# A selective-scan block with a quantized feed-forward: x loaded first, x1 by column halves, more low parts on VectorE, new orders

### What is the reference?

```python
h = x * rsqrt(mean(x * x) + EPS) * norm_w
proj = h @ in_proj_w.T                      # gate 8192, hid 8192, B 1024, C 1024, dt 128
hBC = silu(causal_conv(hid_B_C, conv_w, conv_b))     # 4 taps
dt = softplus(dt + dt_bias)
Y = (C B^T * decay) (hid * dt) + D * hid    # in chunks of 128 tokens, 128 heads of 64
yg = Y * silu(gate)
y = yg * rsqrt(mean(yg * yg per group) + EPS) * gnorm_w
x1 = LN(x + x + y @ out_proj_w.T)
gate, up, down = (w - zeros) * scales       # int 0..15, groups of 128
out = LN(x1 + (silu(x1 @ gate) * (x1 @ up)) @ down)
```

### Which lines change?

Chunks 2 and 3 of x are loaded ahead of weight unit 0, all four chunks are squared, normed and transposed before the products with unit 0, and the fillers there go from 98 matmuls to 48. For the last group, `project_out` writes two half-width banks; sum, statistics, norm, transposition, high part and low part of x1 are made half by half. The low parts of feed-forward units 13, 15, 17 and 19 move from GpSimd to VectorE. `ffn_lo(6)` moves from before to after x1. On all engines the orders of the calls of the eight groups are permuted (about 1,700 lines of such calls are left out here).

```diff
--- before.py
+++ after.py
@@ -77,7 +77,7 @@
 
 RAW = raw_order()
 RAW_AT = {x: r for r, x in enumerate(RAW)}
-LO_ON_DVE = [f in (6, 8, 10, 12, 14, 16, 18, 20) for f in range(NFU)]
+LO_ON_DVE = [f in (6, 8, 10, 12, 13, 14, 15, 16, 17, 18, 19, 20) for f in range(NFU)]
 BESIDE = [f for f in range(NFU) if f not in ON_RING]
 WITH_SUMS = list(range(11, NFU))
 QG = D // P
...
     def scale_bank(f, half):
 
+        if f == WITH_SUMS[0]:
+            return bL[1 - half]
         return (bB if half else bL[1]) if f in WITH_SUMS else bP[half]
+
+    def x1_bank(half):
+
+        return (bA if half else bB)[:, 0:D // 2]
 
     with nc.Block() as block:
...
             load_x(0)
             load_norm()
             load_x(1)
-            load_unit(0)
             load_x(2)
             load_x(3)
+            load_unit(0)
             load_unit(1)
             load_conv()
...
                 pe.wait_ge(S["act_yh"], 2 * g + u // 2 + 1)
                 pe.wait_ge(S["dve_yl"], 2 * g + u // 2 + 1)
-                for j in range(2):
+                for half in range(2 if g == G - 1 else 0):
+                    for j in range(2):
+                        k = 2 * u + j
+                        kp, ws = slice(k * P, (k + 1) * P), slice(j * D + half * D // 2, j * D + (half + 1) * D // 2)
+                        mm = three(x1_bank(half), yhl[:, 0, kp], yhl[:, 1, kp], wr[:, 0, m % RS, ws], wr[:, 1, m % RS, ws],
+                                   first=(k == 0), last=(k == NB - 1))
+                    if u == NO - 1 and half == 0:
+                        mm.then_inc(S["pe_out"], 1)
+                for j in range(2 if g < G - 1 else 0):
                     k = 2 * u + j
                     kp, ws = slice(k * P, (k + 1) * P), slice(j * D, (j + 1) * D)
...
                     elif f == WITH_SUMS[0]:
                         pe.wait_ge(S["dve_yg"], 2 * G)
-                        pe.wait_ge(S["dve_acc"], G)
                     else:
                         pe.wait_ge(S["dve_dqh"], n - 1)
+                        if f == WITH_SUMS[1]:
+                            pe.wait_ge(S["dve_x1"], 2)
                     pe.matmul(scale_bank(f, half)[:, :], pick_unit[:, unit_row(f), :], scales[:, half * HALF:(half + 1) * HALF],
                               start=True, stop=True).then_inc(S["pe_sc"], 1)
 
             def x1_transposed():
 
-                pe.wait_ge(S["dve_x1"], 1)
-                for k in range(KD):
-                    mm = pe.transpose(bT_[0][:, k * P:(k + 1) * P], acc[:, k * P:(k + 1) * P], ident[:, :])
-                mm.then_inc(S["pe_x1T"], 1)
+                for half in range(2):
+                    pe.wait_ge(S["dve_x1"], half + 1)
+                    for k in range(2):
+                        ks = slice((2 * half + k) * P, (2 * half + k + 1) * P)
+                        mm = pe.transpose(bT_[half][:, k * P:(k + 1) * P], acc[:, ks], ident[:, :])
+                    mm.then_inc(S["pe_x1T"], 1)
 
...
             def gate_up_high():
 
                 pe.wait_ge(S["dve_dqh"], 2 * (WITH_SUMS[0] - NE))
-                pe.wait_ge(S["act_x1"], 1)
                 for f, u, w, o in gate_up_blocks():
                     if u == 0:
                         ffn_ready(FFN_UNITS.index(("gu", 0, f)))
                     for k in range(KD):
+                        if f == u == 0 and k % 2 == 0:
+                            pe.wait_ge(S["act_x1"], k // 2 + 1)
                         ws, ks = slice((u * KD + k) * P, (u * KD + k + 1) * P), slice(k * P, (k + 1) * P)
                         pe.matmul(o, w[:, 0, ws], x1T[:, 0, ks], start=(f == u == k == 0), stop=False)
                         pe.matmul(o, w[:, 1, ws], x1T[:, 0, ks], start=False, stop=False)
 
             def gate_up_low():
 
-                pe.wait_ge(S["dve_x1l"], 1)
+                pe.wait_ge(S["dve_x1l"], 2)
                 for f, u, w, o in gate_up_blocks():
                     for k in range(KD):
                         ws, ks = slice((u * KD + k) * P, (u * KD + k + 1) * P), slice(k * P, (k + 1) * P)
...
                 pe.wait_ge(S["act_hh"], d + 1)
                 pe.wait_ge(S["dve_hl"], d + 1)
+                if d == 0:
+                    pe.wait_ge(S["dve_dqh"], 2 * (WITH_SUMS[0] - NE + 1))
                 for f in range(2):
                     for part in range(2):
...
             def x1_sums():
 
-                pe.wait_ge(S["act_x1"], 1)
-                pe.wait_ge(S["dve_x1l"], 1)
+                pe.wait_ge(S["act_x1"], 2)
+                pe.wait_ge(S["dve_x1l"], 2)
                 pe.wait_ge(S["pool_pick"], 2)
...
             g5, g6, g7 = G - 3, G - 2, G - 1
             keep_going(banks[3], 24)
             norm_rows()
-            keep_going(banks[3], 16)
+            keep_going(banks[3], 14)
             x_channels(0)
-            keep_going(banks[3], 6)
+            keep_going(banks[3], 5)
             x_channels(1)
-            keep_going(banks[3], 30)
+            x_channels(2)
+            keep_going(banks[3], 5)
+            x_channels(3)
             first_hi(0)
             first_hi(1)
-            keep_going(banks[3], 14)
+            first_hi(2)
+            first_hi(3)
             first_lo(0)
             first_lo(1)
-            x_channels(2)
-            first_hi(2)
             first_lo(2)
-            x_channels(3)
-            keep_going(banks[3], 8)
-            first_hi(3)
+            steps(0)
             first_lo(3)
-            steps(0)
             steps(1)
             item(0, 2)
             steps(2)
...
             scale_rows(11)
             keep_going(bT_[1], 30)
             x1_transposed()
-            keep_going(bT_[1], 10)
+            keep_going(bB, 10)
             gate_up_high()
             x1_sums()
-            scale_rows(12)
             gate_up_low()
             gate_up(1)
+            scale_rows(12)
             gate_up(2)
             scale_rows(13)
             scale_rows(14)
@@ -1207,15 +1225,15 @@
             scale_rows(15)
             down(1)
             scale_rows(16)
+            down(2)
             scale_rows(17)
             gate_up(3)
             scale_rows(18)
             gate_up(4)
+            gate_up(5)
             scale_rows(19)
-            down(2)
+            down(3)
             scale_rows(20)
-            gate_up(5)
-            down(3)
             gate_up(6)
             down(4)
             down(5)
...
             def x1_hi():
-                act.wait_ge(S["pe_x1T"], 1)
-                act.activation(x1T[:, 0, :], bT_[0][:, :], ACT.Copy).then_inc(S["act_x1"], 1)
+                for half in range(2):
+                    act.wait_ge(S["pe_x1T"], half + 1)
+                    act.activation(x1T[:, 0, half * D // 2:(half + 1) * D // 2], bT_[half][:, 0:D // 2], ACT.Copy).then_inc(S["act_x1"], 1)
 
...
             square_x(0)
+            mv_rows(0)
             square_x(1)
-            h_hi(0)
-            h_hi(1)
-            split_unit(0)
             square_x(2)
             square_x(3)
+            h_hi(0)
+            split_unit(0)
+            h_hi(1)
             h_hi(2)
-            split_unit(1)
             w_dt_hi()
...
                 dve.wait_ge(S["pool_r"], g + 1)
                 if g > 0:
                     dve.wait_ge(S["dve_acc"], g)
-                to = bA[:, :] if g == G - 1 else acc[:, :]
-                dve.scalar_tensor_tensor(out=to, in0=bB[:, :], scalar=rs[:, g:g + 1], in1=acc[:, :], op0=ALU.mult, op1=ALU.add
+                dve.scalar_tensor_tensor(out=acc[:, :], in0=bB[:, :], scalar=rs[:, g:g + 1], in1=acc[:, :], op0=ALU.mult, op1=ALU.add
                                          ).then_inc(S["dve_acc"], 1)
...
 
-            def layernorm(v, to, done, normed, r):
-
-                dve.bn_stats(stat[:, 0:6], v).then_inc(done, 1)
-                dve.wait_ge(done, 1)
-                dve.bn_aggr(mvar[:, :], stat[:, 0:6]).then_inc(done, 1)
-                dve.wait_ge(done, 2)
-                dve.tensor_scalar(rstd[:, :], mvar[:, 1:2], EPS, None, ALU.add).then_inc(done, 1)
-                dve.wait_ge(r, 1)
-                dve.tensor_scalar(to, v, mvar[:, 0:1], rstd[:, 0:1], ALU.subtract, ALU.mult).then_inc(normed, 1)
+            def x1_summed():
+
+                dve.wait_ge(S["pool_r"], G)
+                dve.wait_ge(S["dve_acc"], G - 1)
+                for half in range(2):
+                    dve.wait_ge(S["pe_out"], NO * G + half)
+                    v = x1_bank(half)
+                    dve.scalar_tensor_tensor(out=v, in0=v, scalar=rs[:, G - 1:G], in1=acc[:, half * D // 2:(half + 1) * D // 2],
+                                             op0=ALU.mult, op1=ALU.add).then_inc(S["dve_acc"], 1)
+                    dve.wait_ge(S["dve_acc"], G + half)
+                    dve.bn_stats(stat[:, 6 * half:6 * half + 6], v).then_inc(S["dve_ln1"], 1)
 
             def x1_normed():
-                dve.wait_ge(S["dve_acc"], G)
-                layernorm(bA[:, :], acc[:, :], S["dve_ln1"], S["dve_x1"], S["pool_r1"])
```

(365 more changed lines are left out.)

897 lines of the change are left out of this document (411 added, 486 removed).

### Where does the old version spend its time?

One profiled execution on the slowest core, in us unless ns is written; L12 is line 12 of the kernel. 1 busy time (PEld: TensorE's weight loads), 2 busy tenths in 40 slices (PEclk: granted clock), 3 DMA queues, 4 the chain that ended last, 5 costly groups with the idle time before them and its releaser, 6 DMA issues.

```text
span 447.3 us, 9136 instructions; the slowest of 8 cores (446.0 to 447.3 us)
## 1 busy us (share of the span) xinstructions
PE 432.6 (97%) x3163; PEld 251.8 (56%) x3163; DVE 365.1 (82%) x626; ACT 372.8 (83%) x600; POOL 378.5 (85%) x285
## 2 busy tenths in 40 slices
PE   8899999999999999999999999999999999899994
PEld 7854554455555555555555555555555555557683
DVE  3479987889879986997879768985988999987773
ACT  3699999899898899899998999989889899835340
POOL 4658858897999979999999999998999999994450
PEclk9999999999999999999999999999999999999999
DMA  8766853762629318646444675454545354138100
GB/s 202 230 188 164 197 189 103 236 205 78 210 99 297 117 55 252 220 118 213 145 141 113 192 236 189 154 190 134 197 143 171 121 172 147 51 107 317 48 16 24
DMA packets 24382, 71.35 MB, mean 160 GB/s; under 512 B 6020, under 2 KB 7086, under 8 KB 24338
## 3 DMA queue, kind: packets, MB, share of 16 engines
q1 hardware_dynamic: 24338, 70.78, 50.6%
HBM read 70.09 MB, written 0.67 MB: 158 GB/s over the span
## 4 chain that ended last, share of the span: by engine, by line
PE 81%; POOL 5%; DVE 5%; issue 4%; ACT 2%; DMA 1%; POOLq 0%; DVEq 0%; SPq 0%; ACTq 0%
PE bank L492 22%; PE bank L494 22%; PE bank L493 22%; PE bank L644 5%; POOL wr L2826 2%; PE bank L488 1%; DVE hid L1997 1%; POOL x L2842 1%; PE bank L693 1%; PE bank L619 1%; PE bank L772 1%; POOL hid L2913 1%; DVE btmp L1997 1%; DMA nw<-norm_w 1%; POOL x2f L2913 1%
## 5 line engine op out<-in xcount | busy, mean ns | idle before, releaser
L2826 POOL TENSOR_TENSOR wr<-wst,wr 128x1024 bf16<-128x1024 f32 x104 | 220.5, 2137 | 19.3 <-ACT wr L1232 19.3
L1997 DVE SCALAR_TENSOR_TENSOR hid<-bank,cparam,hid 128x511 f32<-128x511 f32 (+2 forms) x192 | 141.3, 744 | 30.8 <-ACT hid L1261 28.3
L1232 ACT ACTIVATE wr<-wst 128x1024 bf16<-128x1024 f32 x104 | 107.8, 1051 | 4.1 <-PE bank L494 4.1
L492 PE MATMUL bank<-hT,wr 128*128 128x512 bf16 (+1 forms) x304 | 108.9, 363 | 0.4 <-DVE hid L1997 0.3
L493 PE MATMUL bank<-hT,wr 128*128 128x512 bf16 (+1 forms) x304 | 109.0, 362 | 0.0
L494 PE MATMUL bank<-hT,wr 128*128 128x512 bf16 (+1 forms) x304 | 108.9, 362 | 0.0
L2842 POOL TENSOR_TENSOR x<-x2f,x 128x512 bf16<-128x512 f32 x48 | 58.5, 1222 | 7.6 <-ACT x L1333 7.5
L1261 ACT ACTIVATE hid<-bank,cparam 128x512 f32<-128x512 f32 x64 | 49.5, 774 | 11.4 <-PE bank L494 10.4
L494 PEld LDWEIGHTS bank<-hT,wr 128*128 128x128 bf16 x304 | 29.7, 98 | 32.1
L492 PEld LDWEIGHTS bank<-hT,wr 128*128 128x128 bf16 x304 | 29.7, 98 | 32.0 <-DVE hid L1997 2.3
L493 PEld LDWEIGHTS bank<-hT,wr 128*128 128x128 bf16 x304 | 29.8, 98 | 29.2
(11 more groups left out here) (294 smaller groups left out, 958.2 us busy)
## 6 DMA issues: line engine op xcount, KB each, us to landing
wst<-w_in SPq DMA_DIRECT2D x72, 512.0 KB, 4.3
wst<-w_out SPq DMA_DIRECT2D x32, 512.0 KB, 4.4
fst<-wgu SPq DMA_DIRECT2D x8, 512.0 KB, 6.7
wst<-wgu SPq DMA_DIRECT2D x6, 512.0 KB, 4.1
fw<-sgu SPq DMA_DIRECT2D x4, 512.0 KB, 8.2
wst<-wdn SPq DMA_DIRECT2D x4, 512.0 KB, 6.1
fst<-wdn SPq DMA_DIRECT2D x3, 512.0 KB, 3.5
hid<-x SPq DMA_DIRECT2D x4, 256.0 KB, 5.1
```

The costliest lines, as they stand in the source:

```text
L492: pe.matmul(out_ap, a_hi, b_hi, start=first, stop=False)
L1232: act.activation(wr[:, 0, n % RS, :], wst[:, r % RW, :], ACT.Copy).then_inc(S["act_Wh"], 1)
L1997: dve.scalar_tensor_tensor(out=o, in0=src, scalar=cparam[:, g, i, 3 - d:4 - d], in1=o, op0=ALU.mult, op1=ALU.add).then_inc(S[("dve_tap1", ...
L2826: pool.tensor_tensor(wr[:, 1, n % RS, :], wst[:, RAW_AT["unit", n] % RW, :], wr[:, 0, n % RS, :], ALU.subtract).then_inc(S["pool_Wl"], 1)
```

### How long did it take before?

| what | value |
|---|---|
| times of three runs | 449.35, 450.11, 506.19 us (median 450.11) |
| the profiled execution, its time | 449.27 us |
| its span, slowest core | 447.3 us |
| spans of the cores | 446.0 to 447.3 us |
| TensorE (PE) busy | 432.6 us, 97% |
| VectorE (DVE) busy | 365.1 us, 82% |
| ScalarE (ACT) busy | 372.8 us, 83% |
| GpSimd (POOL) busy | 378.5 us, 85% |
| share of the chain that ended last | PE 81%, POOL 5%, DVE 5%, issue 4%, ACT 2%, DMA 1% |

### What did the forecast say?

The prediction took TensorE to bound the kernel from about 22 to 390 us, leaving gains only at the two ends: 4 + 1.3 + 1 = 6.3 us off 450.1 gives about 444 us, range 439.5 to 449.5.

### What happened to the run time?

New time over old: 0.9897, so faster.

The changed kernel takes 445.17 us (median of four runs: 444.69, 445.01, 445.34 and 527.77 us), the kernel before 449.78 us in the same comparison (449.35, 449.45, 450.11 and 506.19 us). The ratio is 0.9897, 95% interval 0.9881 to 0.9913: 1.0% faster, by 4.6 us.

A forecast was written before the change was run, and what follows sets the result against it.

The forecast's parts named there:

- the opening: Start of the kernel: all squares of x come first, products with unit 0 end near 18 us, not 22.1; 4 us off.
- x1: From the sum of x1 to the first product reading it, 4.8 us in a line: work by halves takes 1.3 us off.
- the feed-forward: Tail, 410 to 420 us, TensorE idle 1.7 us: four low parts moved to VectorE and the new order win 1 us.
- TensorE as the bound of the middle: About 22 to 390 us: TensorE has no idle time at 30 to 50 us, so new orders there count as nothing.
- the low part of weight unit 0 end near 13.5 us: Opening: with all squares first, the low part, which began at 12.04 us before, should end near 13.5 us.
- the squares of x, late in ScalarE's order: Opening: chunk 2 is squared only at 11.86 us, standing in ScalarE's order behind the high parts and unit 0.
- 1 us in the forecast: Opening: the price of the new load order, unit 0 landing up to 1 us later.
- the first half of the sum and its statistics hide under the last matmuls: x1 by halves: this hiding, with norm, transposition and high part overlapping, was to take about 1.3 us off.

### Why the prediction came close in sum, and missed in its terms

I forecast 444 us (439.5 to 449.5); 445.17 us was measured. I said 6.3 us off, from the opening (4), x1 (1.3) and the feed-forward (1). It was 4.6 us, and two of the three terms were too large, while one that I did not have was worth 1.1 us.

- **TensorE as the bound of the middle: right.** With only the opening changed, every later stage took what it took before (333.24 us against 333.33 us from the dt products to the last input projection), so the earlier start came through whole. With all the new orders the middle won 0.44 us and the last `project_out` stage lost 0.47 us, together nothing, as forecast. What costs the 0.47 us was not taken apart.
- **The opening, forecast at 4 us: the mis-sized term.** It moved the end of the dt products (the small products that give dt, one for each of four chunks) by 1.75 us, and alone it was worth 2.1 us of time (ratio 0.9953). I had the low part of weight unit 0 end near 13.5 us and the products with it end near 18, from 22.1 us before. The low part ended at 14.2 us, as before, and the products, the first dt products among them, at 21.1 us. Two sizes were wrong. First, I took the squares of x, late in ScalarE's order, for what held the low part back, and it did not move (12.08 us, from 12.04), since the high part ahead of it began at 10.95 us, as before (10.91 us). Second, I left 4.5 us between the low part and the end of the products; TensorE needed 6.8 us for them, from 14.28 to 21.1 us, without a gap. They began that late because a 1.9 us copy stood between the first square and the second, and norms and transpositions stood behind it. With the copy moved away the median core ended its dt products 1.6 us earlier, and yet the kernel took 445.16 us: on the slowest core the fifth weight unit landed only at 25.3 us, TensorE waited 1.6 us before 34.6 us, and the stretch up to the last input projection took 334.6 us in place of 332.9. So the landings of x and of unit 0 (1.1 us later than before, 1 us in the forecast) were not the bound of the opening on the profiled core, and a later load sets how much more an earlier opening can give.
- **x1 by halves, forecast at 1.3 us: 0.22 us.** The step that failed was "the first half of the sum and its statistics hide under the last matmuls". They hid in part, by some 0.4 us, but a half costs more than half: 0.49 and 0.43 us against 0.76 and 0.70 us for the whole width. VectorE got to the second half only at 394.78 us, after the matmuls had ended at 394.3 us, and finished the norm 3.5 us after the last matmul, against 3.6 us before. Transposition and high part by halves did overlap, so that the high part of x1 was ready 4.5 us after the last matmul, not 4.9 us. Then the first product of the feed-forward waited 0.3 us longer for a scaling of 1.28 us that stands in VectorE's order behind the norm. The Trainium skill, page "VectorE: DVE Perf Modes", section "The TRN2 errata — SBUF-src ops pay a fixed extra latency per instruction", has for VectorE from PSUM to SBUF a fixed part of 120 cycles beside the cycles of the elements, at 0.96 GHz; as an estimate from it, 256 and 512 columns would take 0.39 and 0.66 us. The statistics, which go that way, took 0.43 and 0.70 us: the fixed part is there, and a little larger.
- **The feed-forward, forecast at 1 us: 0.94 us, but not by the low parts.** With the four low parts back on GpSimd the stage took 38.97 us again. What differs from the kernel before in both are the orders of TensorE and VectorE: on TensorE `down(2)` and `gate_up(5)` now stand between the products that spread the scales (`scale_rows`), on VectorE the scalings stand elsewhere too, and TensorE waits 0.8 us for VectorE's scaling, not 1.6 us. That these orders are the cause is argued from the waits, and by exclusion of the low parts; neither order was run alone.
- **The store: missing from the forecast, 1.1 us.** Before, an 8 KB instruction packet fell into the output store at 445.4 us, and the second half of the store landed 3.0 us after its issue. In the changed kernel no packet falls there, and it lands after 1.8 us. Twelve more one-column memsets on VectorE in the kernel before, and nothing else, moved the packet to 431.8 us and gave a ratio of 0.9976 (0.9963 to 0.9989); twelve on GpSimd left it at 446.0 us and gave 1.0004. Why one packet of 8 KB, whose own record takes 0.3 to 0.7 us, delays the landing by over 1 us stays open.

The largest single cause of the measured 4.6 us is the opening: put alone into the kernel before, it gave 2.1 us (447.56 us, ratio 0.9953). Everything except the opening gave 2.0 us by itself (447.69 us, ratio 0.9955), and of these the store is 1.1 us and the feed-forward 0.9 us. The two add to 4.1 us, and the 0.5 us that are missing are within the noise of the ratios. That the sum came close is luck in part: the store made up for a third of what the opening and x1 fell short of.

### What carries over to other kernels?

Before an order of calls is named as the bound of an opening, follow the chain back to what the first product waits for, and add up the engine's own work behind it. An earlier start can run into a later load: here the fifth weight unit took back on the slowest core what 1.6 us in the opening had won. Cut an operation in halves only if both the fixed cost of the extra one and what stands behind it in that engine's order leave something. When two versions differ in a stretch whose code is the same, look at the instruction packets in the DMA view before calling it noise or crediting the change.

### What did the runs show of the hardware?

I had not expected the fetch of instructions to show up in the time. In the eight profiles of this case, on eight cores each, the second half of the store landed 2.70 to 3.06 us after its issue in the three kernels with VectorE's packet in the store, and 1.80 to 1.96 us in the kernels without. The Trainium skill, page "Runtime: NRT & Kernel Launch", section "Instruction fetch mechanics", says that the sequencer fetches ahead by a DMA queue of its own, in blocks of 16 KiB, and that the cost is mostly hidden. In the page of the profile one instruction queue moved 26 packets with 0.43 MB, which agrees; the other, which carried the packet in the store, moved packets of 8 KB, which does not. And here a fetch cost 1.1 us, not of an engine but of the store, the last thing that the kernel does.

The stages were also steadier than I thought: from the first gate product to the last matmul the eight cores of a run agree within 0.1 us, while the end of the dt products lies between 24.6 and 25.6 us after the change, and loads of 512 KB in the opening landed at very different times over the cores of one run, with the copy moved: weight unit 0 at 9.8 to 12.2 us, the fifth unit at 21.6 to 25.3 us.
